# Attention with a gated feed-forward: a tile's queries made at the fourth step of a head and a head's queries turned at the third, instead of the other way round

**Profiler page.** The page is one execution under the profiler, slowest core; times in us unless marked ns, Lnnn a source line. Parts: engine busy times, 40 slices in busy tenths (PEclk is TensorE's granted clock), DMA queues, the critical chain, the costliest instruction groups (busy, mean ns, idle before and its releaser), DMA issues.

```text
span 979.9 us, 26289 instructions
## 1 busy us (share of the span) xinstructions
PE 947.9 (97%) x9099; PEld 850.9 (87%) x9099; DVE 857.3 (87%) x2301; ACT 776.6 (79%) x2209; POOL 558.5 (57%) x760
## 2 busy tenths in 40 slices
PE   5999999999999999999999999999999999999987
PEld 4888888988898989898889888998989898889876
DVE  5979787686889998999998999899989989999996
ACT  3445455553999889998998898999989998999884
POOL 4324343720785488559746965796589459845500
PEclk9999999999999999999999999999999999999999
DMA  9586863500867858876897578667867886877784
GB/s 314 186 259 197 241 212 129 157 22 9 159 115 145 177 104 153 159 149 110 160 162 144 114 147 180 123 130 147 182 111 141 153 160 112 155 120 146 130 168 100
DMA packets 400531, 146.55 MB, mean 150 GB/s; under 512 B 342672, under 2 KB 394768, under 8 KB 400400
## 3 DMA queue, kind: packets, MB, share of 16 engines
q1 hardware_dynamic: 399488, 144.49, 69.3%
q10 hardware_dynamic: 912, 0.39, 0.1%
HBM read 45.48 MB, written 16.78 MB: 64 GB/s over the span
## 4 chain that ended last, share of the span: by engine, by line
PE 86%; DVE 8%; ACT 3%; issue 2%; DMA 1%; DVEq 0%; POOL 0%; SPq 0%; POOLq 0%
PE bank L262 23%; PE bank L288 14%; PE bank L1351 10%; PE bank L926 8%; PE bank L909 8%; PE bank L1331 8%; PE bank L294 5%; PE bank L1312 3%; DVE split L1241 2%; DVE probs L1209 2%; PE bank L1297 2%; ACT probs L1161 1%; PE bank L833 1%; DMA x_in<-in_L_attn_hidden_states 1%; PE bank L850 1%
## 5 line engine op out<-in xcount | busy, mean ns | idle before, releaser
L1161 ACT ACTIVATE probs<-probs,neg_max 128x128 f32<-128x128 f32 (+3 forms) x512 | 292.3, 571 | 24.6 <-DVE neg_max L1209 22.4
L1209 DVE CUSTOM_DVE_ANT_0 probs<-bank,mask 128x128 f32<-128x128 f32 (+3 forms) x512 | 248.6, 486 | 58.4 <-PE bank L262 50.0
L1241 DVE SCALAR_TENSOR_TENSOR split<-probs,split 128x768 f16<-128x768 f32 x252 | 248.8, 987 | 0.0
L251 POOL TENSOR_TENSOR q_turn<-q_tok,cos 128x256 f32<-128x256 f32 x120 | 110.8, 923 | 183.1 <-ACT q_tok L1141 179.6
L1170 ACT ACTIVATE split<-probs 128x768 f16<-128x768 f32 x252 | 187.3, 743 | 0.0
L262 PE MATMUL bank<-keyt_h,qt_h 128*128 128x256 f32 (+2 forms) x384 | 146.5, 381 | 12.0 <-DVE neg_max L1209 9.1
L1351 PE MATMUL bank<-lat,turned 128*128 128x64 f16 x3840 | 133.8, 193 | 0.5 <-issue 0.5
L711 ACT ACTIVATE gelu<-bank,b1t 128x512 f32<-128x512 f32 x64 | 44.3, 692 | 112.1 <-PE bank L909 109.8
L257 POOL TENSOR_TENSOR q_tok<-q_turn 128x256 f32<-128x256 f32 x120 | 126.6, 1055 | 9.4
L262 PE MATMUL bank<-keyt_h,qt_l 128*128 128x256 f32 (+2 forms) x384 | 129.4, 337 | 0.0
L262 PE MATMUL bank<-keyt_l,qt_h 128*128 128x256 f32 (+2 forms) x384 | 129.2, 337 | 0.0
(11 more groups left out here) (145 smaller groups left out, 2478.9 us busy)
## 6 DMA issues: line engine op xcount, KB each, us to landing
w_in<-in_L_ffn_w SPq DMA_DIRECT2D x16, 1024.0 KB, 6.3
xs<-xt_scratch SPq DMA_DIRECT2D x28, 256.0 KB, 3.3
x_in<-in_L_attn_hidden_states SPq DMA_DIRECT2D x8, 512.0 KB, 5.0
z_scratch<-z SPq DMA_DIRECT2D x16, 256.0 KB, 3.4
gate<-z_scratch SPq DMA_DIRECT2D x16, 256.0 KB, 3.2
aside<-in_L_attn_hidden_states SPq DMA_DIRECT2D x16, 256.0 KB, 3.3
out<-gate SPq DMA_DIRECT2D x16, 256.0 KB, 2.6
turned<-split SPq DMA_TRANSPOSE x252, 3.5
```

The lines of the kernel that those rows point to most:

```text
L251: engine.tensor_tensor(q_turn[:, 0], tok, keep["cos"][:, t, :].unsqueeze(1).to_broadcast([P, GH, ROPE]), ALU.mult)
L1161: act.activation(span, span, ACT.Exp, scale=-1.0, bias=neg_max[:, t:t + 1], accum_out=sums[:, h % 2, t:t + 1]).then_inc(s_probs, 1)
L1209: dve.tensor_tensor_reduce(out=probs[:, h % 2, home(t)], in0=score_bank[s % 2][:, 0:N], in1=mask[:, SEQ - N:SEQ], scale=-SCALE, scalar=-NE ...
L1241: dve.scalar_tensor_tensor(split[:, h % 2, 1, cols], probs[:, h % 2, cols], P_SCALE, split[:, h % 2, 0, cols], ALU.mult, ALU.subtract).the ...
```

**Timings so far.**

| | before |
|---|---|
| time, median of 3 | 982.47 us (981.29 to 983.12) |
| the profiled execution's own time | 981.66 us |
| its span | 979.9 us |
| TensorE matmul (PE) busy | 947.9 us, 97% |
| weight load (PEld) busy | 850.9 us, 87% |
| VectorE (DVE) busy | 857.3 us, 87% |
| ScalarE (ACT) busy | 776.6 us, 79% |
| GpSimd (POOL) busy | 558.5 us, 57% |
| granted TensorE clock | 0.999 |
| TensorE's share of the chain that ended last | 86%, DVE 8%, ACT 3% |

**Computes.**

```python
xn = _layernorm(x)
q_a = xn @ q_a_w.T                      # 192 wide
q = rmsnorm(q_a, q_a_ln_w) @ q_b_w.T    # 16 heads of 128 + 64
kv_a = xn @ kv_a_w.T                    # 64 latents + 64 rotated
kv = rmsnorm(c_kv, kv_a_ln_w) @ kv_b_w.T
...                                     # cos/sin rotation of the 64-wide parts
scores = jnp.einsum('bhqd,bhkd->bhqk', q_full, k_full) * SCALING
attn = softmax(where(causal, scores, min))
s = einsum('bhqk,bhkd->bhqd', attn, v) ... @ o_w.T
g = silu(ffn(xn, w1, b1, w2, b2))       # gelu between w1 and w2
return x + s * g
```

**Modification.** In each head, the job that makes one tile's queries moves from the third step to the fourth, and the job that transposes one head's queries moves from the fourth step to the third. All engines take their order from this list, so TensorE's matmuls, ScalarE's copies, GpSimd's rotation and VectorE's subtraction move with it. The first transpose of a group of four heads needs all four rotated tiles of the group; the last tile was made five steps ahead of it, and is now made three steps ahead.

```diff
--- before.py
+++ after.py
@@ -999,9 +999,9 @@
         for g in range(GROUPS):
             window = UNITS * b + TILES * GH * g
             if TILES * GH * 2 <= window or b > 0 or g > 1:
-                timed += [(window - 2 * TILES * GH + 4 * t + 2, ("query", b, (g, t))) for t in range(TILES)]
+                timed += [(window - 2 * TILES * GH + 4 * t + 3, ("query", b, (g, t))) for t in range(TILES)]
             if b > 0 or g > 0:
-                timed += [(window - TILES * GH + 4 * j + 3, ("queryT", b, (g, j))) for j in range(GH)]
+                timed += [(window - TILES * GH + 4 * j + 2, ("queryT", b, (g, j))) for j in range(GH)]
         if b > 0:
             timed += [(UNITS * (b - 1) + s, ("latent", b, t)) for t, s in enumerate(LATENT_STEPS)]
             timed += [(UNITS * (b - 1) + s, ("flip", b, t)) for t, s in enumerate(FLIP_STEPS)]
```

**Predicted.** TensorE was taken to set the attention stage's pace, VectorE close behind. Third-score waits of 6 us plus boundary waits of 3 us, less about 1 us for waits falling together, gave 990.5 us, range 981 to 1003.

**After the run.** Slower: a run takes 0.66% more time than it did.

| | before | changed |
|---|---|---|
| time, median | 982.42 us (981.29 to 983.12) | 988.83 us (988.48 to 989.19) |
| ratio to before | | 1.0066, 95% interval 1.0049 to 1.0084 |
| the profiled execution's span | 979.9 us | 987.4 us |
| PE / PEld busy | 947.9 / 850.9 us | 950.9 / 850.0 us |
| DVE busy | 857.3 us | 834.1 us |

The kernel is 6.4 us slower. VectorE and GpSimd show fewer busy microseconds, and that with the same instructions. The clock is at its upper level in both, so the loss is waiting.

A forecast was written before the change was run, and what follows sets the result against it.

The forecast's parts named there:

- The forecast's first step: VectorE's 0.55 us subtraction moves ahead of the 128x512 split; first reduction about 0.46 us later, third scores wait about 0.25 us.
- one head in four at 0.2 us, 6 us: Third scores waiting for the delayed first reduction: roughly one head in four loses about 0.2 us, 32 x 0.2 = 6 us.
- heads with a projection or latents have slack: Heads with a projection or latents in TensorE's way were to absorb the later first reduction; no size given.
- its 0.25 us: Worked head: first reduction from 551.32 to 551.78, ending near 552.1; third scores, started at 551.88, wait about 0.25 us.
- 1.7 us of slack: Group's first transpose: last rotation ended at 564.11, transpose's load started at 565.85; its new place is at 564.06.
- 31 waits of 0.1 us at 3 us: Group boundaries: some of 31 wait for the last rotation, about 0.1 us each, 3 us.
- 6 + 3 - 1 = 8 us: Third scores' waits 6 us, group boundaries 3 us, less about 1 us for waits that fall together.
- The strongest way to a faster kernel: Earlier fourth scores bring the fourth maximum sooner; TensorE's about 15 us of waits shrink by a third: 977.5 us; faster 0.16.

**Why the prediction was right on the time, and where its steps were off.**

The forecast was 990.5 us, slower; the change measured 988.83 against 982.42 us, ratio 1.0066 (1.0049 to 1.0084). A head has four query tiles, and its first to fourth scores and reductions are those of these tiles (128x128, 128x256, 128x384 and 128x512). The two score banks alternate, so the third scores wait for the first reduction and the next head's second scores for the fourth. Heads are counted from 0.

**Main cause.** VectorE's 0.55 us subtraction for the transposed queries moved from behind a head's first reduction to before the 128x512 split that precedes this reduction. The third scores waited for the reduction: 0.44 us in one head of the trace, where it started 1.82 us after the fourth reduction's end and not 1.33. With the subtraction put back behind the first reduction, and the work banks handed out otherwise, the kernel took 981.27 us (ratio 0.9989); with the same banks and the subtraction left in its new place it took 988.35 us (1.0068). The difference of 0.0079 is 7.8 us, more than the whole loss. The forecast's first step was this: a first reduction that comes 0.46 us later (it was 0.49) and third scores that wait. It is confirmed.

**Its size was too small, and the heads were others.** The forecast took one head in four at 0.2 us, 6 us; putting the subtraction back gave 7.8 us. It had said that heads with a projection or latents have slack. By the traces two things decided: the length of the split directly ahead of the first reduction, and what else VectorE does there. Means of six sequences, in us:

| head | that split, before / changed | period, before / changed |
|---|---|---|
| 3 | 0.66 / 0.77 | 4.84 / 5.32 |
| 5 | 0.65 / 0.69 | 5.48 / 5.85 |
| 9 | 0.66 / 0.77 | 5.10 / 5.30 |
| 10 | 0.66 / 1.07 | 6.05 / 6.41 |
| 6 | 1.77 / 0.77 | 7.12 / 6.68 |
| 1 and 15 | 1.24 / 0.66 | 5.03 / 4.83 |
| 13 | 1.22 / 0.66 | 5.47 / 4.82 |

Where the split was short already, the subtraction's half microsecond came on top. Where it had been long, it became shorter by more than the subtraction added, and the head did not grow. Heads 3, 5 and 9 (and 7, which grew by 0.13 us) are also those where VectorE makes two scalings of the latents (L217, L218) between the fourth and the first reduction; head 10 has three subtractions of flips ahead of the fourth. Heads 4 and 8 had short splits and did not grow, and they have a projection and latents: there the forecast's slack held. Head 10 has a projection too, and grew. The head on which the forecast worked out its 0.25 us (first reduction at 551.32) is head 6: its third scores did not wait at all, since the split ahead, 1.76 us before, took 0.77 us.

**The boundary.** The forecast saw 1.7 us of slack used up at a group's first transposes, which need the last rotated tile, and put 31 waits of 0.1 us at 3 us. With the boundary put back as well as the subtraction, the kernel took 978.59 us instead of 981.27, so the boundary costs 2.7 us (about 0.9 to 4.5 us). The sum was right, but its split over the boundaries was not: the one at head 12 waits 0.88 us, the one at head 0 waits 0.29 us, and those at heads 4 and 8, where latents stand ahead of the transposes, mostly do not wait. Head 12 grew by 0.75 us and head 13, which has a shorter split as well, became 0.65 us shorter.

**What the forecast left out.** It had no term for GpSimd: it took VectorE's durations as they were. With subtraction and boundary both back, what remains of the change, with the other banks, made the kernel faster, 0.9962 (0.9948 to 0.9977), about 3.7 us. So the account is 7.8 + 2.7 - 3.7 = 6.8 us, by ratios to before, which is the 1.0068 of the changed kernel with the other banks. The forecast's 6 + 3 - 1 = 8 us came near it partly by luck: a first cost taken too small and a gain left out nearly cancel. In the trace the 128x512 splits fell from 1034 to 745 ns in the mean. Before, 57 of the 105 between 300 and 900 us had started beside GpSimd's second rotation product (L252) and took 1.21 to 1.25 us; six beside its addition to `gate` (L1127) took 1.76 to 1.77 us; the other 42 took 0.65 to 0.66 us. Timeline before:

```profile
589.99 0.74 POOL L252 TENSOR_TENSOR q_turn<-q_tok,sin 128x256 f32<-128x256 f32 x1
...
590.06 1.22 DVE L1241 SCALAR_TENSOR_TENSOR split<-probs,split 128x512 f16<-128x512 f32 x1
```

and the same head in the changed kernel:

```profile
595.43 0.66 DVE L1241 SCALAR_TENSOR_TENSOR split<-probs,split 128x512 f16<-128x512 f32 x1
595.73 0.96 POOL L251 TENSOR_TENSOR q_turn<-q_tok,cos 128x256 f32<-128x256 f32 x1 [3.34 <-ACT q_tok L1141]
```

Before, the product started first (589.99), the split was issued 0.07 us later and ended at 591.28, 0.55 us after the product's end. After, the queries' copy comes later, the split starts first and takes 0.66 us, and it is GpSimd's product that is long (0.96 us against 0.74). The Trainium skill, page "SBUF — State Buffer", section "SBUF: two separate sides", says that a VectorE operation with two SBUF inputs and a GpSimd operation that reads SBUF need one shared port pair, which is an exclusive lock: who starts first holds it for its whole instruction. These two pairs agree with it on who loses; the time lost, 0.56 and 0.22 us, is a little less than the overlap of 0.67 and 0.36 us.

That the 3.7 us come from the shorter splits is argued from the traces; no run changed them alone. The traces show where it would come from: before, in heads 1, 13 and 15, the third scores started 0.17 to 0.19 us later behind the mixing matmuls (L1351) than in the changed kernel, and with subtraction and boundary both back heads 1 and 15 still took 4.81 us instead of 5.03.

**The other side.** The strongest way to a faster kernel was that earlier fourth scores let the fourth reduction come sooner, and TensorE's waits for the maxima shrink by a third. The fourth reductions had stood idle for only 2.5 us in 500 us before and for 0.0 after, so little was to be won in that way. The waits of the second scores for these reductions did fall, from 10.1 to 5.4 us in six sequences, and those of the third scores for the first reductions rose from 2.5 to 7.8 us. The fall is in heads 6 and 13, right behind the new stalls of TensorE in heads 5 and 12; that VectorE caught up during these stalls is argued, not shown. It mattered that the queries moved too: with the transposes alone moved to the third step, ahead of the fourth scores together with the queries, the kernel took 1009.65 us (1.0282), and the fourth reductions waited 27.8 us in 600 us.

**What to carry to other kernels.**

When two jobs of equal place in a schedule are swapped, follow every engine's part of each job to what stands directly behind it, and ask which buffer that releases: here a 0.55 us subtraction on VectorE, an engine busy for 87% of the span, cost 7.8 us. A swap also changes who inherits a rotated buffer: moved alone, the queries made the flips wait for a bank held by VectorE, and handing the banks out by the time at which they come free took that kernel from 987.90 to 983.99 us. Look at waits by place and not by sum; TensorE's wait for the maxima was 11.1 us before and 10.9 after, in other heads and steps. And ask of each instruction that moves, or that something moves next to, which GpSimd operation it now runs beside: a duration read before the change need not hold behind it.

**What the runs showed of the hardware.**

The same 128x512 split took 0.66 us, or 1.21 to 1.25 us when GpSimd's 0.74 us product had started 0.04 to 0.07 us before it, or 1.76 to 1.77 us when an addition of about 1.28 us on GpSimd had. In the head shown above GpSimd's rotation began 1.16 us ahead of the split before the change and 0.30 us behind it after, and this decided which of the two engines lost the time. VectorE's busy time is inflated by such stretches: it fell from 857.3 to 834.1 us with the same 2301 instructions, while the kernel got slower.
